# GpSimd sends the routed rows in pairs, with one tile's scatters between two pairs

## Chip, cores, metric

One core of a Trainium2 chip. The metric is the device time of one execution in microseconds.

## What is computed

A decoder layer over 64 x 64 = 4096 tokens of width 128: a state-space scan, a gated attention over a context, and a mixture of 8 experts with the top 2 taken, each followed by a residual and a layer norm. The last part is the one that the change concerns:

```python
logits = jnp.einsum('btd,de->bte', x, gate_w)
probs = jax.nn.softmax(logits, axis=-1)
expert_weights, expert_indices = jax.lax.top_k(probs, TOP_K)
expert_weights = expert_weights / expert_weights.sum(-1, keepdims=True)
for i in range(E):
    wi = jnp.where(expert_indices == i, expert_weights, 0.0).sum(-1)
    h = jax.nn.silu(jnp.einsum('btd,df->btf', x, w1[i])) * jnp.einsum('btd,df->btf', x, w3[i])
    out = out + jnp.einsum('btf,fd->btd', h, w2[i]) * wi[..., None]
```

## The kernel before

Tokens are handled in 8 chunks (`NCH`) of 512. The first half of the time is the scan over the chunks. Then come rounds: in round c, chunk c+1 is in the attention, chunk c in its normalisation, and chunk c-1 is routed (logits, top 2, ranks within the experts). Routing ends on VectorE with `idx`, the place of each row in `xg_dram`, a buffer in HBM with a region for each expert. VectorE then makes a table (`wide_table`) that says for the next tiles which expert and which rows they take.

**Rows.** In the following round GpSimd sends that chunk's rows to `xg_dram`: `send_rows`, eight indirect DMAs of 128 rows (two choices times four blocks), line 744. All rows of one chunk are called a batch here; batch c-2 is sent in round c. Even batches come from `x2r`, odd ones from `x2r_last`, and each kind counts on its own semaphore in `rows_sent`.

**Tiles.** An expert tile is 256 rows of one expert (tiles 0 to 24) or 128 rows (25 to 45, the late ones). For tile i:
- SP loads its rows (`load_x`, line 521, into `xin`, six buffers) and its expert's weights (`load_w`, line 528, 768 KB into `wslot`, four buffers).
- TensorE turns it (`turn_x`, line 1054), does the two up products (`up`, line 1071, into `pB` and `py`) and the down product (`down`, line 1084). A wide tile has two units, the halves of the hidden width; tile i+1 is turned within the last unit of tile i, and the down product of tile i comes after the first unit of tile i+1.
- ScalarE does the silu (line 1369) and weighs the rows with their share (`weigh`, line 1386, into `yt`, four buffers: it waits until the scatter of two wide tiles before has landed, `y_out`).
- VectorE multiplies the halves (`product_h`, line 1797).
- GpSimd scatters the weighed rows to `y2_dram` (`scatter`, line 753, two indirect DMAs for a wide tile), after `weigh`.

**Which tiles where.** From round 5 on (`BARE = 5`) each round has tiles, a first and a second group:

| round | first | second | rows that GpSimd sends |
|---|---|---|---|
| 5 | 0, 1 | 2, 3, 4 | batch 3 |
| 6 | 5, 6 | 7, 8 | batch 4 |
| 7 | 9, 10 | 11, 12 | batch 5 |
| 8 | 13, 14 | 15, 16 | batch 6 |
| last | 17 to 45 | | batch 7 |

`scatters` with tile i in its range issues the scatter of tile i-1, so that `scatters(first[0:1])` of round 6 is the scatter of tile 4.

**Who needs which rows.** `load_x` waits for a whole batch: tiles 5 to 8 for batch 3, tiles 9 to 12 for batch 4, 13 to 16 for batch 5, 17 to 20 for batch 6, the others for batch 7:

```python
sent = min(b, NCH - 1)
sp.wait_ge(rows_sent[sent % 2], 128 * (sent // 2 + 1))
```

SP works its queue in order: load of tile i, weights of tile i, load of tile i+1 and so on; `load_w` waits for the down product of tile i-4, `load_x` for the scatter of tile i-6. The first group of round c+1 is loaded after the second group of round c. Ahead of tiles 23 and 25 SP writes four regions of zeros each (`zero_rows`). Every engine's order is written out by hand; no scheduler moves anything.

Of the kernel before, what the change touches and what calls it, by code (L numbers as in the profile page):

```python
# [17 lines left out]
def decoder_layer(nc, x_T, ctx_tok, ctx_T, W_dtw, W_dt_T, b_dt, A_log, W_BC_T, Dp, ln_g, ln_b, W_out_T,  # L18
# [10 lines left out]
    NCH = T // CH  # L29
    TB = CH // P  # L30
# [6 lines left out]
    with ctx:  # L37
# [334 lines left out]
        BARE = 5  # L372
# [5 lines left out]
        def row_buffers(c):  # L378

            return (x2r_last, idx_last) if c % 2 else (x2r, idx)  # L380
# [23 lines left out]
        def first_tiles(c):  # L404

            if c == 5:
                return range(0, 2)
            return range(TB * (c - 5) + 1, TB * (c - 5) + 3) if c >= 6 else range(0)

        def second_tiles(c):  # L410

            if c == 5:
                return range(2, TB + 1)
            return range(TB * (c - 5) + 3, TB * (c - 4) + 1) if c >= 6 else range(0)
# [5 lines left out]
        LAST_TILES = range(second_tiles(NCH).stop, NTIL)  # L420
# [157 lines left out]
        def _(pool):  # L578
# [147 lines left out]
            def start_mask(c):  # L726

                if 2 <= c < BARE + 2:
                    pool.wait_ge(z2_done, c - 1)
                pool.wait_ge(maxima_loaded, 32 * c + 32)  # L730
                if c:
                    pool.wait_ge(D_done, c)
                nc.gpsimd.tensor_tensor(lmask.rearrange("p (m s) -> p m s", s=S), maskT[:].unsqueeze(1).to_broadcast(v16),  # L733
                                        mb.rearrange("p (m s) -> p m s", s=S), ALU.subtract).then_inc(causal_done, 1)

            def send_rows(c, k):

                if k == 0:
                    pool.wait_ge(rows_done, c + 1)
                    pool.wait_ge(idx_done, c + 1)  # L740
                rows, places = row_buffers(c)
                for b in range(TB):
                    m = k * TB + b
                    nc.gpsimd.indirect_dma_start(  # L744
                        out=xg_dram, out_offset=bass.IndirectOffsetOnAxis(ap=places[:, m:m + 1], axis=0),
                        in_=rows[:, k, b], in_offset=None).then_inc(rows_sent[c % 2], 16)

            def scatter(i):
                pool.wait_ge(y_cp, i + 1)
                pool.wait_ge(x_in[i % NX], 16 * (i // NX + 1))  # L750
                for a in range(halves(i)):
                    q = first_unit(i) + a
                    nc.gpsimd.indirect_dma_start(  # L753
                        out=y2_dram, out_offset=bass.IndirectOffsetOnAxis(ap=xin[:, i % NX, a, D:D + 1].bitcast(i32), axis=0),
                        in_=yt[:, q % 4], in_offset=None).then_inc(y_out[q % 4], 16)

            def scatters(tiles):
                for i in tiles:
                    if i >= 1:
                        scatter(i - 1)  # L760
# [1 line left out]
            start_mask(0)  # L762
            add_residual(NCH - 1)
            for c in range(-1, NCH + 1):
                first = first_tiles(c)
                if c >= 2:
                    send_rows(c - 2, 0)
                scatters(first[0:1])
                if c >= 2:
                    send_rows(c - 2, 1)  # L770
                scatters(first[1:])
                if c + 2 < NCH:
                    start_mask(c + 2)
                scatters(second_tiles(c))
            send_rows(NCH - 1, 0)
            scatters(LAST_TILES[0:1])
            send_rows(NCH - 1, 1)
            scatters(LAST_TILES[1:])
            scatter(NTIL - 1)

            for c in range(NCH):
# [1183 lines left out]
```

## Time and profile before

| | us |
|---|---|
| median of 3 runs | 667.32 |
| lowest, highest | 666.15, 671.91 |
| the profiled execution's own time | 664.37 |
| its span | 662.8 |

The span is what the profiler saw of the profiled execution, from its first to its last instruction; all rows below are on its clock. TensorE, VectorE, ScalarE and GpSimd run at once, each its own instructions in order. A row of a timeline has the start, the duration, the instruction, and in brackets the idle time just before it and what ended it. Line numbers are those of the kernel before. In the profile `y_dram` is the tensor `y2_dram`.

### The profile page before, as it was taken

The numbers are of one execution on the slowest core, as the hardware profiler recorded it, in microseconds if no ns is written. First come the engines' busy times: TensorE is split into PE (matmuls) and PEld (weight loads), VectorE is DVE, ScalarE is ACT, GpSimd is POOL, SyncE is SP. The second block draws the span as 40 slices with busy tenths as digits, with TensorE's granted clock in tenths as the row PEclk, the third lists the DMA queues.
The fourth block names the chain that finished last, engine by engine and source line by source line (L and its number), as shares of the span: only waits on it lengthen the run. The fifth ranks groups of instructions, "written<-read, shape, count | busy, mean of one in ns | idle before, by whom it ended". The sixth has DMA issues, their size and how long they took to land.

```text
span 662.8 us, 10788 instructions
## 1 busy us (share of the span) xinstructions
PE 532.4 (80%) x3387; PEld 377.6 (57%) x3387; DVE 427.2 (64%) x862; ACT 321.5 (49%) x727; POOL 370.1 (56%) x301
## 2 busy tenths in 40 slices
PE   2588999998899988897674699797996999999600
PEld 0234445353444544786564488686885888999600
DVE  1499989999999994168888765656646222222165
ACT  1464767768677645322222255454643233333327
POOL 1487979898897965311665533626375332423251
PEclk9999999999999989555555599898998899999955
DMA  5334334444544443444634947353536365889394
GB/s 157 129 129 162 129 128 170 166 153 152 177 138 167 172 163 68 88 82 65 107 87 81 230 169 214 101 172 106 199 118 242 113 190 183 287 296 314 123 269 112
DMA packets 83320, 104.51 MB, mean 158 GB/s; under 512 B 40785, under 2 KB 64593, under 8 KB 83137
## 3 DMA queue, kind: packets, MB, share of 16 engines
q1 hardware_dynamic: 74576, 90.99, 45.8%
q0 software_dynamic: 4320, 8.92, 4.0%
q10 hardware_dynamic: 4368, 3.93, 2.1%
q8 instruction: 27, 0.44, 0.3%
q14 instruction: 29, 0.23, 0.1%
HBM read 91.48 MB, written 12.34 MB: 157 GB/s over the span
## 4 chain that ended last, share of the span: by engine, by line
PE 34%; POOL 20%; issue 13%; DVE 13%; DMA 8%; ACT 3%; SPq 1%; POOLq 0%; ACTq 0%; DVEq 0%
POOL hc L646 13%; PE pB L1071 10%; PE pq L1084 6%; PE py L826 4%; PE pa L987 3%; PE py L1071 3%; DMA dx<-in_ctx_T 2%; DMA wslot<-in_expert_w 2%; POOL y_dram L753 2%; ACT x_all L1465 1%; PE pq L1054 1%; DMA x_all<-y_dram 1%; DMA y_dram<-dx,xin 1%; POOL xg_dram L744 1%; DMA Crep<-c_dram 1%
## 5 line engine op out<-in xcount | busy, mean ns | idle before, releaser
L646 POOL TENSOR_TENSOR hc<-h,Crep 128x1024 f32<-128x1024 f32 x64 | 149.5, 2353 | 16.2 <-DVE h L1515 14.8
L753 POOL DMA_INDIRECT y_dram<-dx,xin x71 | 68.9, 971 | 128.3 <-ACT dx L1386 119.1
L826 PE MATMUL py<-hc,ident 128*128 128x512 f32 x256 | 122.3, 606 | 8.0 <-POOL hc L646 8.0
L1071 PE MATMUL pB<-Crep,wslot 128*128 128x256 f32 (+1 forms) x556 | 113.8, 350 | 7.7 <-DVE Crep L1797 6.8
L1071 PEld LDWEIGHTS pB<-Crep,wslot 128*128 128x128 f32 x556 | 87.2, 199 | 23.2 <-DVE Crep L1797 10.8
L1506 DVE TENSOR_TENSOR u<-dx,pC 128x1024 f32<-128x1024 f32 x64 | 77.2, 1206 | 18.5 <-PE pC L815 18.3
L826 PEld LDWEIGHTS py<-hc,ident 128*128 128x128 f32 x256 | 47.5, 192 | 54.9 <-issue 38.7
L1515 DVE TENSOR_TENSOR_SCAN h<-pB,u 128x1024 f32<-128x1024 f32 x32 | 73.1, 2283 | 0.9 <-ACT pB L1204 0.6
L1515 DVE TENSOR_TENSOR_SCAN h<-pa,u 128x1024 f32<-128x1024 f32 x32 | 73.0, 2282 | 0.0
L1797 DVE TENSOR_TENSOR u<-u,pB 128x512 f32<-128x512 f32 x36 | 24.7, 687 | 71.1 <-PE pB L1071 62.0
L1797 DVE TENSOR_TENSOR Crep<-u,pB 128x512 f32<-128x512 f32 x35 | 24.0, 687 | 63.2 <-PE pB L1071 48.7
L1386 ACT ACTIVATE dx<-pq,xin 128x128 f32<-128x128 f32 x71 | 23.3, 365 | 68.1 <-PE pq L1084 68.1
L815 PE MATMUL pC<-bcs,sel 96*128 96x512 bf16 x128 | 39.0, 387 | 15.7 <-DVE u L1506 10.1
L1204 ACT ACTIVATE pa<-delta,Aneg 128x512 f32<-128x512 f32 x64 | 41.4, 679 | 20.3 <-DVE h L1515 18.5
L1204 ACT ACTIVATE pB<-delta,Aneg 128x512 f32<-128x512 f32 x64 | 41.3, 676 | 12.5 <-DVE h L1515 12.5
L987 PE MATMUL pa<-x1T_all,dx 32*64 32x64 f32 x512 | 32.5, 294 | 15.0 <-DVE h L1595 7.5
L744 POOL DMA_INDIRECT xg_dram<-x2r,idx x32 | 33.6, 1051 | 18.1 <-DVE idx L1741 9.6
L733 POOL TENSOR_TENSOR u<-maskT,h 128x1024 f32<-128x1024 f32 x8 | 18.8, 2348 | 43.6 <-DVE plog L1643 36.8
L744 POOL DMA_INDIRECT xg_dram<-x2r_last,idx_last x32 | 32.3, 1008 | 18.1 <-DVE idx_last L1741 9.6
L1071 PE MATMUL py<-Crep,wslot 128*128 128x256 f32 (+1 forms) x180 | 39.5, 353 | 1.1 <-DMA wslot<-in_expert_w 1.1
L987 PEld LDWEIGHTS pa<-x1T_all,dx 32*64 32x64 f32 x512 | 27.0, 197 | 21.8 <-issue 11.6
L1369 ACT ACTIVATE u<-pB 128x512 f32<-128x512 f32 x36 | 21.5, 597 | 34.7 <-PE pB L1071 34.6
(225 smaller groups left out, 947.5 us busy)
## 6 DMA issues: line engine op xcount, KB each, us to landing
wslot<-in_expert_w SPq DMA_DIRECT2D x46, 768.0 KB, 4.8
Crep<-c_dram SPq DMA_DIRECT2D x64, 512.0 KB, 3.7
h<-m_dram SPq DMA_DIRECT2D x16, 256.0 KB
xin<-xg_dram SPq DMA_DIRECT2D x25, 130.0 KB, 3.8
cT_st<-in_ctx_T SPq DMA_DIRECT2D x8, 256.0 KB, 4.0
dx<-in_ctx_T SPq DMA_DIRECT2D x8, 256.0 KB, 3.2
delta<-in_ctx_tok SPq DMA_DIRECT2D x32, 64.0 KB
hc<-y_dram SPq DMA_DIRECT2D x8, 256.0 KB, 8.4
```

What stands on the lines that cost most here:

```text
L646: nc.gpsimd.tensor_tensor(hc[:, K % 4], h[:, K % 3], Crep[:, K % 4].rearrange("p a t -> p (a t)"), ALU.mult).then_inc(hc_done, 1)
L744: nc.gpsimd.indirect_dma_start(out=xg_dram, out_offset=bass.IndirectOffsetOnAxis(ap=places[:, m:m + 1], axis=0), in_=rows[:, k, b], in_off ...
L753: nc.gpsimd.indirect_dma_start(out=y2_dram, out_offset=bass.IndirectOffsetOnAxis(ap=xin[:, i % NX, a, D:D + 1].bitcast(i32), axis=0), in_= ...
L815: last = nc.tensor.matmul(pC[:, i], sel[:, 2 * k + i], bcs[:, c % 2], start=True, stop=True)
L826: last = nc.tensor.matmul(py[:], ident[:], hc[:, K % 4, i * CH:(i + 1) * CH], start=False, stop=(K % STEPS == STEPS - 1 and i == 1))
L987: last = nc.tensor.matmul(pa[S * j:S * j + S, 0, s0:s0 + S], cTc[rows, t0:t0 + S], x1T_all[rows, c * CH + t0:c * CH + t0 + S], start=True, ...
L1071: last = nc.tensor.matmul(bank[:, o * a * P:(o + 1) * a * P], wslot[:, i % NW, stage * F + f * P:stage * F + (f + 1) * P], xgT[i % 2][:, 0 ...
L1084: last = nc.tensor.matmul(pq[:, PAIR + t * P:PAIR + (t + 1) * P], hs[i % 2][:, at:at + P], wslot[:, i % NW, 2 * F + f * D:2 * F + (f + 1) ...
L1204: last = nc.scalar.activation(bank[:, i], delta[:, c % 2], ACT.Exp, scale=Aneg[:, n:n + 1])
L1506: nc.vector.tensor_tensor(u[:, K % 3].rearrange("p (a t) -> p a t", a=2), dx[:, c % 2].unsqueeze(1).to_broadcast([P, 2, CH]), pC[:], ALU.m ...
L1515: nc.vector.tensor_tensor_scan(h[:, K % 3], bank[:].rearrange("p a t -> p (a t)"), u[:, K % 3], 0.0, ALU.mult, ALU.add).then_inc(h_done, 1)
L1797: nc.vector.tensor_tensor(hs[i % 2][:, k * F:(k + 1) * F], sil[:, n % 2], pB[:, 1], ALU.mult).then_inc(mul_done, 1)
```

## The change

Only GpSimd's order changes. `send_rows(c, lo, hi)` now sends the places lo to hi-1 of a batch. In rounds 2 to 4 all eight still go at once, ahead of `start_mask`. In rounds 5 to 8 they go in four pairs: two, the scatter of one tile, two, the scatter of the next, two, a third tile's scatter, two, and then the rest. In the last part two go, then the scatter of tile 16, two, the scatter of tile 17, and the last four. In round 5 the mask of chunk 7 (`start_mask`, line 733) comes after the third pair.

```diff
--- before.py
+++ after.py
@@ -733,14 +733,14 @@
                 nc.gpsimd.tensor_tensor(lmask.rearrange("p (m s) -> p m s", s=S), maskT[:].unsqueeze(1).to_broadcast(v16),
                                         mb.rearrange("p (m s) -> p m s", s=S), ALU.subtract).then_inc(causal_done, 1)
 
-            def send_rows(c, k):
-
-                if k == 0:
+            def send_rows(c, lo, hi):
+
+                if lo == 0:
                     pool.wait_ge(rows_done, c + 1)
                     pool.wait_ge(idx_done, c + 1)
                 rows, places = row_buffers(c)
-                for b in range(TB):
-                    m = k * TB + b
+                for m in range(lo, hi):
+                    k, b = m // TB, m % TB
                     nc.gpsimd.indirect_dma_start(
                         out=xg_dram, out_offset=bass.IndirectOffsetOnAxis(ap=places[:, m:m + 1], axis=0),
                         in_=rows[:, k, b], in_offset=None).then_inc(rows_sent[c % 2], 16)
@@ -762,20 +762,28 @@
             start_mask(0)
             add_residual(NCH - 1)
             for c in range(-1, NCH + 1):
-                first = first_tiles(c)
-                if c >= 2:
-                    send_rows(c - 2, 0)
-                scatters(first[0:1])
-                if c >= 2:
-                    send_rows(c - 2, 1)
-                scatters(first[1:])
-                if c + 2 < NCH:
+                first, second = first_tiles(c), second_tiles(c)
+                if c < BARE:
+                    if c >= 2:
+                        send_rows(c - 2, 0, 8)
                     start_mask(c + 2)
-                scatters(second_tiles(c))
-            send_rows(NCH - 1, 0)
+                else:
+                    send_rows(c - 2, 0, 2)
+                    scatters(first[0:1])
+                    send_rows(c - 2, 2, 4)
+                    scatters(first[1:])
+                    send_rows(c - 2, 4, 6)
+                    if c + 2 < NCH:
+                        start_mask(c + 2)
+                    scatters(second[0:1])
+                    send_rows(c - 2, 6, 8)
+                    scatters(second[1:])
+            send_rows(NCH - 1, 0, 2)
             scatters(LAST_TILES[0:1])
-            send_rows(NCH - 1, 1)
-            scatters(LAST_TILES[1:])
+            send_rows(NCH - 1, 2, 4)
+            scatters(LAST_TILES[1:2])
+            send_rows(NCH - 1, 4, 8)
+            scatters(LAST_TILES[2:])
             scatter(NTIL - 1)
 
             for c in range(NCH):
```

In round 6 GpSimd's queue stood like this before (`x_in4` is waited for by the scatter of tile 4, `x_in5` by that of tile 5, `x_in0` by that of tile 6; rows of L744 are the sends of batch 4):

```order
L744 DMA xg_dram<-x2r,idx 34688x130 [waits idx_done,rows_done]
L744 DMA xg_dram<-x2r,idx 34688x130 x3
L753 DMA y2_dram<-dx,xin 10112x128 [waits x_in4,y_cp]
L753 DMA y2_dram<-dx,xin 10112x128
L744 DMA xg_dram<-x2r,idx 34688x130 x4
L753 DMA y2_dram<-dx,xin 10112x128 [waits x_in5,y_cp]
L753 DMA y2_dram<-dx,xin 10112x128
L753 DMA y2_dram<-dx,xin 10112x128 [waits x_in0,y_cp]
L753 DMA y2_dram<-dx,xin 10112x128
```

And it stands like this now:

```order
L744 DMA xg_dram<-x2r,idx 34688x130 [waits idx_done,rows_done]
L744 DMA xg_dram<-x2r,idx 34688x130
L753 DMA y2_dram<-dx,xin 10112x128 [waits x_in4,y_cp]
L753 DMA y2_dram<-dx,xin 10112x128
L744 DMA xg_dram<-x2r,idx 34688x130 x2
L753 DMA y2_dram<-dx,xin 10112x128 [waits x_in5,y_cp]
L753 DMA y2_dram<-dx,xin 10112x128
L744 DMA xg_dram<-x2r,idx 34688x130 x2
L753 DMA y2_dram<-dx,xin 10112x128 [waits x_in0,y_cp]
L753 DMA y2_dram<-dx,xin 10112x128
L744 DMA xg_dram<-x2r,idx 34688x130 x2
```

The last two sends of the batch moved from behind the scatter of tile 4 to behind the scatter of tile 6; rounds 7 and 8 are alike.

At the beginning of the last part GpSimd's queue stood like this before (`x_in4` belongs to tile 16, `x_in5` to tile 17; L744 sends batch 7):

```order
L744 DMA xg_dram<-x2r_last,idx_last 34688x130 [waits idx_done,rows_done]
L744 DMA xg_dram<-x2r_last,idx_last 34688x130 x3
L753 DMA y2_dram<-dx,xin 10112x128 [waits x_in4,y_cp]
L753 DMA y2_dram<-dx,xin 10112x128
L744 DMA xg_dram<-x2r_last,idx_last 34688x130 x4
L753 DMA y2_dram<-dx,xin 10112x128 [waits x_in5,y_cp]
L753 DMA y2_dram<-dx,xin 10112x128
```

And it stands like this now (`x_in0` belongs to tile 18):

```order
L744 DMA xg_dram<-x2r_last,idx_last 34688x130 [waits idx_done,rows_done]
L744 DMA xg_dram<-x2r_last,idx_last 34688x130
L753 DMA y2_dram<-dx,xin 10112x128 [waits x_in4,y_cp]
L753 DMA y2_dram<-dx,xin 10112x128
L744 DMA xg_dram<-x2r_last,idx_last 34688x130 x2
L753 DMA y2_dram<-dx,xin 10112x128 [waits x_in5,y_cp]
L753 DMA y2_dram<-dx,xin 10112x128
L744 DMA xg_dram<-x2r_last,idx_last 34688x130 x4
L753 DMA y2_dram<-dx,xin 10112x128 [waits x_in0,y_cp]
L753 DMA y2_dram<-dx,xin 10112x128
```

The last four sends moved from ahead of the scatter of tile 17 to behind it.

## Rows read from the trace of the kernel before

**Rows 1.** The page: busy time of an engine, and the chain that ended last by engine
```profile
PE 532.4 (80%) x3387; PEld 377.6 (57%) x3387; DVE 427.2 (64%) x862; ACT 321.5 (49%) x727; POOL 370.1 (56%) x301
...
PE 34%; POOL 20%; issue 13%; DVE 13%; DMA 8%; ACT 3%; SPq 1%; POOLq 0%; ACTq 0%; DVEq 0%
```

**Rows 2.** Waits from 330 to 662 us: who waited for whom, us, times, longest
```profile
POOL y_dram L753 <- ACT dx L1386: 119.1, 41, 7.0
...
ACT dx L1386 <- PE pq L1084: 68.1, 40, 3.3
```

**Rows 3.** Waits of SP's queue from 376 to 530 us, same columns
```profile
SPq L376 <- DMA xg_dram<-x2r,idx: 21.6, 2, 11.2
```

**Rows 4.** Timeline of GpSimd, rounds 6 to the last: start, us, instruction, idle before
```profile
419.72 0.96 POOL L753 DMA_INDIRECT y_dram<-dx,xin  x1 [0.30 <-issue]
...
426.02 0.96 POOL L744 DMA_INDIRECT xg_dram<-x2r,idx  x1 [0.31 <-issue]
...
439.00 0.95 POOL L753 DMA_INDIRECT y_dram<-dx,xin  x1 [0.30 <-issue]
...
470.88 0.96 POOL L753 DMA_INDIRECT y_dram<-dx,xin  x1 [0.30 <-issue]
...
496.81 0.96 POOL L753 DMA_INDIRECT y_dram<-dx,xin  x1 [0.30 <-issue]
...
516.71 0.95 POOL L744 DMA_INDIRECT xg_dram<-x2r_last,idx_last  x1 [0.30 <-issue]
...
523.81 0.96 POOL L753 DMA_INDIRECT y_dram<-dx,xin  x1 [0.30 <-issue]
```

**Rows 5.** Timeline of SP's queue, same columns: loads of tiles 9 and 21
```profile
428.54 0.39 SPq L521 DMA_DIRECT2D xin<-xg_dram  x1
...
429.75 0.34 SPq L528 DMA_DIRECT2D wslot<-in_expert_w  x1
...
519.45 0.39 SPq L521 DMA_DIRECT2D xin<-xg_dram  x1
```

**Rows 6.** Timeline of TensorE, same columns
```profile
445.27 0.41 PE L1054 MATMUL pq<-ident,xin 128*128 128x128 f32 x2 [0.35 <-ACT dx L1386]
...
447.00 1.89 PE L1071 MATMUL pB<-Crep,wslot 128*128 128x256 f32 x8
...
454.33 1.03 PE L1026 MATMUL pC<-rw,Crep 128*128 128x8 f32 x8 [3.66 <-DVE Crep L1618]
...
476.02 0.41 PE L1054 MATMUL pq<-ident,xin 128*128 128x128 f32 x2 [0.35 <-ACT dx L1386]
...
477.74 1.89 PE L1071 MATMUL pB<-Crep,wslot 128*128 128x256 f32 x8
...
483.90 3.10 PE L1071 MATMUL pB<-Crep,wslot 128*128 128x256 f32 x12 [0.50 <-DVE Crep L1797]
...
501.44 0.38 PE L1054 MATMUL pq<-ident,xin 128*128 128x128 f32 x2
...
513.95 5.49 PE L1071 MATMUL pB<-Crep,wslot 128*128 128x256 f32 x12 [6.29 <-DVE Crep L1797]
...
534.09 0.41 PE L1054 MATMUL pq<-ident,xin 128*128 128x128 f32 x2
...
534.33 3.00 PE L1071 MATMUL pB<-Crep,wslot 128*128 128x256 f32 x12
```

**Rows 7.** Issue to landing, by tile: xin load at 463.44, xin and wslot from 420 to 560
```profile
DMA to landing us min/median/max: 2.3/2.3/2.3
...
DMA to landing us min/median/max: 1.9/3.8/5.1
...
DMA to landing us min/median/max: 4.1/4.6/5.8
```

**Rows 8.** Timeline of ScalarE: the weighing of tile 4
```profile
415.89 0.62 ACT L1386 ACTIVATE dx<-pq,xin 128x128 f32<-128x128 f32 x2 [2.05 <-PE pq L1084]
```

**Rows 9.** The stretch after a stall: engines' busy us (instructions), PEclk, DMA share, GB/s
```profile
454.30:457.50 3.20, 3.17 (x15) 2.73 (x16) 1.76 (x4) 0.87 (x2) 2.59 (x3) 0.65 0.29 104
```

## The prediction

> **What bounds the kernel now.** I read the page first. TensorE is busy for 80% of the span and holds the largest share of the chain that ended last [rows 1]; in the expert part the work follows TensorE from tile to tile, and the questions are what makes it wait and what GpSimd's order has to do with that. GpSimd's 20% of the chain is mostly the scan part, which the change does not touch, so I went to the waits of the second half. GpSimd's scatters idle 119.1 us, all of it until ScalarE has weighed a tile, and ScalarE's weighing in turn waits 40 times, and only for TensorE's down product [rows 2]. The reader is to see what is missing there: ScalarE never waits until a scatter has landed, though each weighing carries that wait for its buffer. A scatter that comes late costs nothing today.
>
> The other consumer of GpSimd's queue is SP. Twice between 376 and 530 us it stood still until rows of an even batch had landed, for up to 11.2 us [rows 3]; that is the wait in `load_x` for all eight sends of a batch. Nobody felt it, because the tile that was waited for lies a good way ahead. So the profile offers one place with no cost (late scatters) and one with a finite cushion (SP's wait for rows), and the change spends from the second to improve the first.
>
> **The cushion now.** The batches end just before the first tile that needs them: tile 9 needs batch 4, tile 13 batch 5, tile 17 batch 6, tile 21 batch 7. In round 6 the last send starts at 426.02 and lasts 0.96 [rows 4]; SP issues the load of tile 9 at 428.54, 1.56 after the send's end [rows 4, 5], and that tile's weights 1.21 later [rows 5]. TensorE turns tile 9 at 445.27 [rows 6], 16.7 us after the issue.
>
> **The change part by part.** No instruction is added or removed: still 64 sends and 71 scatters. Rounds 2 to 4 keep their order. In rounds 5 to 8 the batch now ends behind three tiles' scatters instead of one (round 5: two instead of none), and each scatter waits for its weighing. The last pair of round 6 stands behind the scatter of tile 6, a tile that TensorE finishes when it is already in tile 7; tile 9 is turned in the second half of tile 8. What is queued behind the waiting sends is everything SP does: load of tile 9, its weights, load of tile 10 and so on, in order.
>
> One step serves three boundaries. From the start S of the second scatter of the tile in question: 0.96 for it, then two sends of 0.30 gap and 0.96 each, so 3.48; 1.56 until SP issues; together S + 5.04. A tile load that SP issues after a pause landed 2.3 us after issue; the median of all is 3.8 and the longest 5.1; weights take 4.6 (4.1 to 5.8) [rows 7].
> - Tile 9. S = 439.00 [rows 4]: issue 444.04, landed 446.3. TensorE wanted it at 445.27 [rows 6]: 1.1 late. TensorE cannot go round it, and behind it stands the half product on which VectorE's routing and table wait, so the lateness passes on in full. Its weights land at 445.25 + 4.6 = 449.9, where TensorE wants them at 447.00 + 1.1 = 448.1; those 1.8 disappear in the 3.66 that it idles for VectorE before 454.33 [rows 6].
> - Tile 13. S = 470.88: issue 475.92, landed 478.2, wanted at 476.02: 2.2. Weights land at 477.13 + 4.6 = 481.7. From 477.74, where it starts on them, to 483.40 (483.90 less the 0.50 idle) TensorE has 5.66 of work [rows 6], which now ends at 487.4 instead of being released at 483.90. Here the weights set the price: 3.5.
> - Tile 17. S = 496.81: issue 501.85, landed 504.2, wanted at 501.44: 2.7. The weights hide behind the 6.29 that TensorE waits for the last table before 513.95 [rows 6].
> - Tile 21. Four sends follow the scatter of tile 17, S = 523.81: 0.96 + 4 x 1.26 ends at 529.8; here SP took 1.79 (517.66 to 519.45, [rows 4, 5]), issue 531.6, landed 533.9, in time for 534.09. The weights land at 532.8 + 4.6 = 537.4; they are wanted a third into the group at 534.33 (3.00 / 3 = 0.95, so 535.3): 2.1.
> - Tile 5. Its batch now ends behind tile 1's scatter, but it is needed only after tile 4, and SP has other loads in front of it: I take 0.
>
> Sum: 1.1 + 3.5 + 2.7 + 2.1 = 9.4 us. Each is a lateness relative to its own round, so they add.
>
> The scatters of tiles 4, 8, 12 and 16 come earlier. Tile 4 was weighed at 416.51 [rows 8] and its scatter left at 419.72, behind four sends [rows 4]; with two ahead it leaves at about 416.8, 2.9 earlier. Worth 0, covered by the missing wait in rows 2. The scatters of tiles that now have a pair ahead of them (6, 10, 14) lose nothing, since the pairs go while GpSimd waits for the weighing.
>
> **The clock.** After the 3.66 idle the granted clock was 0.65 of full over 3.2 us [rows 9], which loses 1.1; after the 6.29 the same twelve products took 5.49 where they take 3.00 at full clock, which loses 2.5; after the 0.50 stall 3.10 against 3.00 [rows 6]. The new stalls (1.1 to 2.7) lie between. At tile 13 two stalls, 2.2 and 2.0, come within 6 us; that is nearest to the 3.66, and I take 1.7 there, the middle of 1.1 and 2.5. Elsewhere 0; upper bound 2.5 at two of the others as well.
>
> By the Trainium skill, TensorE: Matmul & The Clock Gate, Why this matters for your kernels, only a long idle gap between bursts returns the array to its half clock. By that rule each of these stalls alone would leave the clock up, and the sum would be 9.4; the trace's 0.50 and 3.66 rows agree with it but show nothing between.
>
> Sum with the clock 11.1: 664.4 + 11.1 = 675.5 for the profiled execution. That execution (664.4, with a span of 662.8) was 2.9 under the median of 667.3; on the median it is 678.4, and I forecast 678.
>
> **Bounds.** Low side: shortest landings (1.9 for a tile, 4.1 for weights) give 0.7 + 3.0 + 2.3 + 1.6 = 7.6 with no clock loss, and if SP's load of tile 13 goes early by a share of the gain at its scatters, some 2 less: 5.6. High side: a tile landing of 3.8 and weights of 5.8, 2.6 + 4.7 + 4.2 + 3.3 = 14.8, plus clock 1.7 + 5.0: 21.5.
>
> A page prices the loads lower: DMA: Bandwidth & Descriptors, Anatomy of one DMA, of the Trainium skill gives 2.0 us plus bytes at 436 GB/s (a fit for GpSimd's DMAs); by it 768 KB of weights would take an estimated 3.8, tile 13 would cost 2.7 and tile 21 1.3, and the sum would be 9.5 with the clock. No weight load in this stretch landed under 4.1 [rows 7], so the trace does not agree.
>
> **Rivals.**
> 1. The late loads are absorbed. Against my sum speaks nothing but the size of cushions: if VectorE's half product reaches the table early enough, only tile 21 and a part of 13 count, some 4 us: 671. For it: TensorE waits 3.66 and 6.29 behind these places. Against it: those waits are themselves started by the product behind the late turn, so they move along.
> 2. Faster: the late scatters were on the path, through the weighing two tiles on, which needs their buffer. It decides once scatter and landing take over two tiles. Price: 2.9 four times, 11.6: 656. Against it: rows 2, no weighing ever waited for a landing.
> 3. Heavier: each new stall drops the clock and weights come late at every boundary, since the loads behind the late one crowd: 21.5, 689.
> 4. The order does what it says but SP's wait is met early, since the last pair goes while GpSimd idles and lands well before need: 0, 667. Against it: the issue of tile 9 moves from 428.5 to 444.0, 15.5 us, and with 2.3 for the landing that is more than the 16.7 between issue and turn [rows 5, 6].
>
> **How the numbers follow.** Forecast 0.62, rival 3 0.15, rival 1 0.13, rival 4 0.06, rival 2 0.04. The range takes rival 3 nearly whole and rival 1 in part: 669 to 688. A measurement here tells about 1% from no change; over 1% slower (above 674.0) are the forecast, rival 3 and 0.03 of rival 1: 0.80. Within 1%: the rest of 1 and rival 4: 0.16. Faster: 0.04.
>
> **What would show it.** Right: TensorE's turns of tiles 9, 13 and 17 idle for a DMA into xin, the first product of tile 13 or 21 for one into wslot; SP issues tile 9's load next to 444 and its wait for rows is above 25 us a round; ScalarE's weighing still waits for TensorE alone. Wrong: the three turns find their tile there, or the weighing had waited for y_dram.

## The result, and the profile after

Ten executions of each kernel side by side: the changed kernel has a median of 676.69 us (673.09 to 680.85), the kernel before 668.15 (665.81 to 671.91). The ratio is 1.0121 with a 95% interval of 1.0086 to 1.0156, so 8 us slower, with 6 to 10 inside the interval. The ratios here and below are of fast executions alone and are not the quotients of the two medians, from which they differ by up to 0.2%. Where a loss is given in us, it is by the ratio. The forecast was 678 us, in a range of 669 to 688. The profiled execution of the changed kernel took 677.9 us, its span is 676.3: 13.5 more than the profiled one of before, because that one lay 3.8 under the median of its ten and this one 1.2 above.

The page of the changed kernel, busy times and the chain that ended last by engine:

```profile
PE 536.7 (79%) x3387; PEld 381.2 (56%) x3387; DVE 427.2 (63%) x862; ACT 321.1 (47%) x727; POOL 368.9 (55%) x301
...
POOL 27%; PE 22%; issue 21%; DMA 10%; DVE 8%; ACT 3%; SPq 2%; POOLq 0%; ACTq 0%; DVEq 0%
```

Every engine's busy time stands within 5 us of what it was [rows 1]: the time went into waiting. In the chain GpSimd now has 27% where it had 20: the path runs through the sends of rows, which alone have 5% of it where they had 1.

Waits of SP's queue from 376 to 540 us (who waited for whom: us, times, longest):

```profile
SPq L376 <- DMA xg_dram<-x2r,idx: 44.2, 2, 26.0
...
SPq L376 <- DMA xg_dram<-x2r_last,idx_last: 42.8, 3, 20.3
```

SP waits 26.0 us for batch 4 where its longest wait was 11.2 [rows 3]; for the other batches it waits 20.3 or less. The loads of tiles 9, 13, 17 and 21 all come out late. On SP's queue (start, duration, instruction) the rows and the weights of tile 9, the rows of 13 and 17, the rows and the weights of 21:

```profile
444.94 0.39 SPq L521 DMA_DIRECT2D xin<-xg_dram  x1
...
446.14 0.34 SPq L528 DMA_DIRECT2D wslot<-in_expert_w  x1
...
476.26 0.39 SPq L521 DMA_DIRECT2D xin<-xg_dram  x1
...
507.76 0.39 SPq L521 DMA_DIRECT2D xin<-xg_dram  x1
...
539.78 0.39 SPq L521 DMA_DIRECT2D xin<-xg_dram  x1
...
540.98 0.87 SPq L528 DMA_DIRECT2D wslot<-in_expert_w  x1
```

GpSimd's first scatter for tile 4, its two for tile 6 and the last send of batch 4 show what the change moved and where tile 9's load comes from:

```profile
417.69 0.96 POOL L753 DMA_INDIRECT y_dram<-dx,xin  x1 [0.89 <-ACT dx L1394]
...
438.63 0.96 POOL L753 DMA_INDIRECT y_dram<-dx,xin  x1 [3.41 <-ACT dx L1394]
...
439.89 0.96 POOL L753 DMA_INDIRECT y_dram<-dx,xin  x1 [0.30 <-issue]
...
442.42 0.96 POOL L744 DMA_INDIRECT xg_dram<-x2r,idx  x1 [0.30 <-issue]
```

From the start of the second scatter of tile 6, at 439.89, to SP's issue it is 5.05 us; the prediction had 5.04. Tile 4's scatter leaves 2.9 us earlier, as predicted (417.69 less 0.89, by which this profile runs behind the one of before here, is 416.8). The waits from 376 to 560 us show who pays:

```profile
ACT dx L1394 <- PE pq L1092: 36.9, 16, 3.7
...
PE pq L1062 <- DMA xin<-xg_dram: 7.2, 4, 2.6
...
PE pB L1079 <- DMA wslot<-in_expert_w: 7.1, 4, 2.3
```

TensorE now waits four times for a tile's rows (7.2 us) and four times for weights (7.1 us), where before neither stood in this stretch. ScalarE's weighing still waits for TensorE alone, as in [rows 2]. TensorE's own timeline at the four places (idle before it in brackets; L1062 turns a tile, L1079 is an up product, L1092 a down product, L1034 the router's logits):

```profile
447.21 0.44 PE L1062 MATMUL pq<-ident,xin 128*128 128x128 f32 x2 [1.40 <-DMA xin<-xg_dram]
...
450.76 1.99 PE L1079 MATMUL pB<-Crep,wslot 128*128 128x256 f32 x8 [1.81 <-DMA wslot<-in_expert_w]
...
456.24 1.03 PE L1034 MATMUL pC<-rw,Crep 128*128 128x8 f32 x8 [1.71 <-DVE Crep L1626]
...
478.56 0.44 PE L1062 MATMUL pq<-ident,xin 128*128 128x128 f32 x2 [2.59 <-DMA xin<-xg_dram]
...
482.07 3.78 PE L1079 MATMUL pB<-Crep,wslot 128*128 128x256 f32 x8 [1.47 <-DMA wslot<-in_expert_w]
...
489.91 3.00 PE L1079 MATMUL pB<-Crep,wslot 128*128 128x256 f32 x12
...
510.16 0.44 PE L1062 MATMUL pq<-ident,xin 128*128 128x128 f32 x2 [2.65 <-DMA xin<-xg_dram]
...
510.43 1.76 PE L1079 MATMUL pB<-Crep,wslot 128*128 128x256 f32 x4
...
513.70 3.78 PE L1079 MATMUL pB<-Crep,wslot 128*128 128x256 f32 x8 [1.51 <-DMA wslot<-in_expert_w]
...
523.66 4.55 PE L1079 MATMUL pB<-Crep,wslot 128*128 128x256 f32 x12 [3.15 <-DVE Crep L1805]
...
543.08 0.44 PE L1062 MATMUL pq<-ident,xin 128*128 128x128 f32 x2 [0.56 <-DMA xin<-xg_dram]
...
546.72 2.44 PE L1079 MATMUL pB<-Crep,wslot 128*128 128x256 f32 x8 [2.33 <-DMA wslot<-in_expert_w]
...
548.95 3.19 PE L1092 MATMUL pq<-wslot,u 128*128 128x128 f32 x16
```

Two landings (issue to landing) that the sum rests on, the rows of tile 9 and the weights of tile 21:

```profile
DMA to landing us min/median/max: 2.2/2.2/2.2
...
DMA to landing us min/median/max: 5.7/5.7/5.7
```

And the clock after two of the stalls (columns as in [rows 9]; the third last is the granted clock, where 1.00 is the upper of its two levels, 2.4 GHz, and 0.50 the lower, 1.2 GHz). The first stretch follows TensorE's wait for VectorE in round 7, the second the two stalls at tile 13:

```profile
456.20:459.40 3.20, 3.08 (x18) 2.53 (x19) 1.77 (x4) 1.45 (x4) 2.29 (x4) 1.00 0.83 267
...
481.90:485.90 4.00, 3.83 (x10) 3.13 (x11) 3.14 (x17) 0.60 (x1) 1.91 (x2) 0.50 0.93 291
```

**Cost by place.** The first part of the kernel, which the change leaves alone, brings the profiled executions to tile 1 some 6 us apart, so spans of single profiles are poor evidence. I count between turns instead: the time from the turn of tile 8 to that of tile 12, from 12 to 16, 16 to 20 and 20 to 24, less the same in the kernel before (30.72, 25.93, 32.84 and 23.33 us, from turns at 438.77, 469.49, 495.42, 528.26 and 551.59). In the changed kernel the turns stand at 439.66, 469.80, 501.33, 536.63 and 564.62. All kernels of this study, in us (bold: TensorE waits there for the tile's rows, at tile 21 for its rows or its weights):

| kernel | tile 9 | tile 13 | tile 17 | tile 21 |
|---|---|---|---|---|
| changed, first profile | **-0.58** | **+5.60** | **+2.46** | **+4.66** |
| changed, again | **+1.02** | **+5.51** | **+2.60** | **+2.22** |
| only SP's wait added | **+0.86** | **+3.56** | **+0.65** | **+4.03** |
| last part put back | **-0.56** | **+5.08** | **+0.14** | 0.00 |
| rounds put back | +0.99 | +0.01 | -1.64 | **+2.04** |
| weights first | **+1.14** | **+3.00** | **+1.61** | +0.01 |
| batch ends behind two scatters | +0.95 | +0.20 | +0.12 | +0.01 |
| all eight at once | 0.00 | 0.00 | -0.06 | +0.02 |
| two, then six | +0.98 | 0.00 | -1.62 | 0.00 |
| hold tile 9 | **+1.07** | +0.02 | -0.57 | 0.00 |
| hold tile 13 | +1.08 | **+5.75** | -1.04 | +0.01 |
| hold tile 17 | +1.03 | +0.01 | **+0.31** | 0.00 |
| hold tile 21 | +1.07 | +0.02 | -1.59 | **+4.25** |

The four places add up to 12.1 us in the first profile of the changed kernel and to 11.4 in the second, where the ratios give 8 and 11.4: a single profile tells where the time goes better than how much it is.

The column of tile 9 has to be read in kinds. The profiles differ already ahead of it, in the time from the turn of tile 1 to that of tile 8: 56.4 us in the kernel before, all eight at once, the changed kernel's first profile and the last part put back; 57.8 in eight others; 58.6 and 58.7 in hold tile 9 and SP's wait alone. It is not the edits: the four holds and SP's wait alone are the kernel before up to there, and none of them is in its kind. In the first kind tile 9 reads 0.00 twice where it is punctual and -0.58 and -0.56 where it is late. In the second it reads 0.95 to 1.08 six times where it is punctual, and 1.02 and 1.14 where it is late. So within its kind a late tile 9 costs -0.6 or some 0.1 us, and not 1.1. In the third kind both are late, and nothing stands beside them. What makes the kinds is open.

### The profile page after: what moved, and what is told of

It is laid out like the page before. It is cut to its first block, busy times and chain, and to the rows that moved or that the text cites. A ratio compares the mean times of both kernels' runs of the same rounds, so it can differ in the third digit from the quotient of the medians.

```text
span 676.3 us, 10788 instructions
## 1 busy us (share of the span) xinstructions
PE 536.7 (79%) x3387; PEld 381.2 (56%) x3387; DVE 427.2 (63%) x862; ACT 321.1 (47%) x727; POOL 368.9 (55%) x301
## 4 chain that ended last, share of the span: by engine, by line
POOL 27%; PE 22%; issue 21%; DMA 10%; DVE 8%; ACT 3%; SPq 2%; POOLq 0%; ACTq 0%; DVEq 0%
POOL hc L646 13%; POOL y_dram L753 5%; PE pB L1079 5%; POOL xg_dram L744 5%; PE py L834 4%; PE pa L995 3%; PE pq L1092 3%; DMA dx<-in_ctx_T 2%; DMA wslot<-in_expert_w 2%; ACT x_all L1473 1%; PE py L1079 1%; DMA xg_dram<-x2r,idx 1%; DMA y_dram<-dx,xin 1%; DMA x_all<-y_dram 1%; DMA Crep<-c_dram 1%
## 5 line engine op out<-in xcount | busy, mean ns | idle before, releaser
L834 PE MATMUL py<-hc,ident 128*128 128x512 f32 x256 | 120.8, 599 | 8.0 <-POOL hc L646 8.0
L1079 PE MATMUL pB<-Crep,wslot 128*128 128x256 f32 (+1 forms) x556 | 116.9, 356 | 11.3 <-DMA wslot<-in_expert_w 8.0
L1079 PEld LDWEIGHTS pB<-Crep,wslot 128*128 128x128 f32 x556 | 88.5, 201 | 28.3 <-DMA wslot<-in_expert_w 10.3
L744 POOL DMA_INDIRECT xg_dram<-x2r_last,idx_last x32 | 32.2, 1005 | 22.8 <-DVE idx_last L1749 14.2
L744 POOL DMA_INDIRECT xg_dram<-x2r,idx x32 | 32.6, 1020 | 20.4 <-DVE idx L1749 11.8
L1079 PE MATMUL py<-Crep,wslot 128*128 128x256 f32 (+1 forms) x180 | 38.9, 349 | 1.4 <-DMA wslot<-in_expert_w 1.4
```

Source lines behind the costliest of these rows:

```text
L744: nc.gpsimd.indirect_dma_start(out=xg_dram, out_offset=bass.IndirectOffsetOnAxis(ap=places[:, m:m + 1], axis=0), in_=rows[:, k, b], in_off ...
L834: last = nc.tensor.matmul(py[:], ident[:], hc[:, K % 4, i * CH:(i + 1) * CH], start=False, stop=(K % STEPS == STEPS - 1 and i == 1))
L1079: last = nc.tensor.matmul(bank[:, o * a * P:(o + 1) * a * P], wslot[:, i % NW, stage * F + f * P:stage * F + (f + 1) * P], xgT[i % 2][:, 0 ...
```

## The experiments

My theory was that GpSimd's order matters only through the four late loads, and that these loads cost by place. The rivals were that alternating sends and scatters costs by itself, and that late scatters are on the path.

**Last part put back.** The changed kernel with this edit:

```diff
-            send_rows(NCH - 1, 0, 2)
+            send_rows(NCH - 1, 0, 4)
             scatters(LAST_TILES[0:1])
-            send_rows(NCH - 1, 2, 4)
-            scatters(LAST_TILES[1:2])
             send_rows(NCH - 1, 4, 8)
-            scatters(LAST_TILES[2:])
+            scatters(LAST_TILES[1:])
```

> The changed kernel with only its last part put back (four sends, scatter of tile 16, four sends, scatter of tile 17). Theory (late loads, summed over the places where a batch ends): the profile after puts tile 21 at 4.7 us of the shift, so this kernel is 4.7 faster than the changed one, some 4 to 7 us slower than before, and TensorE no longer idles for the weights of tile 21. Rival (the alternation of sends and scatters costs by itself, wherever it is): a fifth of the extra alternations goes, so 1.5 faster than the changed one, about 7 slower than before.

Measured: 672.21 us against 666.76, ratio 1.0083 (1.0052 to 1.0114), 5.5 us slower. The loss at tile 21 is gone (0.00 in the table), and with it TensorE's wait for its weights. Tiles 9 and 13 read as before, and tile 17 reads 0.14 instead of 2.46 though its waits for rows and weights are there (2.69 and 2.27). The time falls in the theory's 4 to 7, but the interval, 3.5 to 7.6 us, holds the rival's 7 as well: the profile speaks for the theory here, and the median does not choose.

**Rounds put back.** The changed kernel with rounds 5 to 8 as before, and only the last part in its new order:

```diff
                 else:
-                    send_rows(c - 2, 0, 2)
+                    send_rows(c - 2, 0, 4)
                     scatters(first[0:1])
-                    send_rows(c - 2, 2, 4)
+                    send_rows(c - 2, 4, 8)
                     scatters(first[1:])
-                    send_rows(c - 2, 4, 6)
                     if c + 2 < NCH:
                         start_mask(c + 2)
-                    scatters(second[0:1])
-                    send_rows(c - 2, 6, 8)
-                    scatters(second[1:])
+                    scatters(second)
```

> The changed kernel with rounds 5 to 8 put back and only the last part changed. Theory: tile 21 alone stays late, 3 to 5 us slower than before, all of it between the turns of tiles 20 and 22. Rival (alternation costs by itself): one of five parts is left, under 2 us.

Measured: 666.60 against 666.76, ratio 0.9982 (0.9957 to 1.0008). The median misses the theory's 3 to 5 us and falls on the side of the rival, under 2 us. The profile shows the late weights of tile 21 all the same, with TensorE's idle time before tile 21's up products:

```profile
537.81 1.99 PE L1076 MATMUL pB<-Crep,wslot 128*128 128x256 f32 x8 [2.00 <-DMA wslot<-in_expert_w]
```

In the table that is 2.04 at tile 21. I took this miss as a question and held tile 21 alone later (below).

**SP's wait alone.** The kernel before, GpSimd untouched:

```diff
+                if i in (9, 13, 17):
+                    sp.wait_ge(up1_done, 2 * i)
+                if i == 21:
+                    sp.wait_ge(up3_done, 2 * i - 1)
                 close_wait(sp)
                 sp.dma_start(xin[:, i % NX, 0:a], xg_dram[ds(row, a * P), :].rearrange("(a p) r -> p a r", p=P)).then_inc(x_in[i % NX], 16)
```

> The kernel before with GpSimd's order untouched, where SP holds the loads of tiles 9, 13 and 17 until TensorE has done the first up product of the tile ahead's second unit, and that of tile 21 until the second up product of tile 20's first unit: the moments at which the changed kernel issues them. Theory: the order of GpSimd matters only through these four issues, so the time is that of the changed kernel, 8 to 13 us slower than before, with turns late by 1, 2.2, 2.7 and at most 1 us. Rival (alternation, or later scatters): 0 to 3 us slower, since no scatter moves.

Measured: 676.51 against 666.76, ratio 1.0125 (1.0075 to 1.0176), where the changed kernel had 1.0121. Holding four loads, with every send and every scatter in its old place in GpSimd's order, makes a loss as large as the whole; the second measurement of the changed kernel, 1.0171 (below), lies in this interval too. The holds are not quite the changed kernel's lateness: TensorE idles 2.57, 2.61 and 2.93 us for the rows of tiles 9, 13 and 17, where it idled 1.40, 2.59 and 2.65. Waits from 376 to 560 us in its profile:

```profile
PE pq L1058 <- DMA xin<-xg_dram: 8.1, 3, 2.9
...
PE pB L1075 <- DMA wslot<-in_expert_w: 5.5, 4, 2.3
```

This is the run that decides: the rival of the alternation needed at most 3 us here.

**Weights first.** The changed kernel, where SP loads the weights of the four tiles ahead of their rows:

```diff
             def load_w(i):
+                sp.wait_ge(tab_done, batch_of(i) - 1)
...
                 for i in tiles:
-                    load_x(i)
-                    load_w(i)
+                    if i in (9, 13, 17, 21):
+                        load_w(i)
+                        load_x(i)
+                    else:
+                        load_x(i)
+                        load_w(i)
```

> The changed kernel, but for tiles 9, 13, 17 and 21 SP loads the weights ahead of the rows, so the weights no longer stand behind the wait for the batch. Theory: the turns stay late (1.4, 2.6, 2.7, 0.6 us), the idle times for weights go; tile 13 costs about 2.5 instead of 5.6, tile 21 about 0.6 instead of 4.7, tile 17 stays at 2.5: 4 to 7 us slower than before. Rival (the turns alone make the cost, weights hide): no change against the changed kernel, 8 to 9 slower than before. Rival (alternation costs by itself): the same, 8 to 9 slower.

Measured: 673.22 against 666.76, ratio 1.0103 (1.0054 to 1.0152), 6.9 us slower. That is in the theory's 4 to 7, but the interval, 3.6 to 10.1, still holds the rivals' 8 to 9. By place it is clearer: tile 13 falls from 5.6 to 3.0, below its value in every other late profile, and tile 21 from 4.7 to 0.01; tile 17 reads 1.61, inside the spread of the late ones. TensorE around tile 13 in this kernel (L1067 turns it, L1084 is an up product):

```profile
480.34 0.44 PE L1067 MATMUL pq<-ident,xin 128*128 128x128 f32 x2 [2.58 <-DMA xin<-xg_dram]
...
480.62 1.44 PE L1084 MATMUL pB<-Crep,wslot 128*128 128x256 f32 x4
...
482.70 2.79 PE L1084 MATMUL pB<-Crep,wslot 128*128 128x256 f32 x8
...
489.09 2.99 PE L1084 MATMUL pB<-Crep,wslot 128*128 128x256 f32 x12
```

The turn idles 2.58 as in the changed kernel, but no wait for weights follows it: the products run on at once.

**Batch ends behind two scatters.** The changed kernel's rounds with one less scatter inside the batch, and the last part as before:

```diff
                     scatters(first[1:])
-                    send_rows(c - 2, 4, 6)
+                    send_rows(c - 2, 4, 8)
                     if c + 2 < NCH:
                         start_mask(c + 2)
-                    scatters(second[0:1])
-                    send_rows(c - 2, 6, 8)
-                    scatters(second[1:])
+                    scatters(second)
```

> The changed kernel, but the last four sends of a batch go together behind the second scatter (two sends, scatter, two sends, scatter, four sends, then the third and fourth scatter), and the last part is as before. There are still three alternations more than none in each round, but the batch ends one tile earlier. Theory (late loads): SP issues tile 9 near 438 and tile 13 near 473 on the clock of before, turns are in time, the weights of tile 13 at most 0.7 late: 0 to 1.5 us slower than before. Rival (alternating sends and scatters costs): about half of the changed kernel's 8.5.

Measured: 667.54 against 666.32, ratio 1.0028 (1.0004 to 1.0051), 1.9 us slower with 0.3 to 3.4 inside. That is a little over the expected 0 to 1.5, most of which lies inside the interval; half of 8.5 does not. Tile 13 loses 0.20, and no turn of tiles 9 to 21 idles for a DMA; only the products of tiles 13 and 17 wait for their weights, 0.70, as expected, and 1.44. Sends in pairs cost at most 3.4 us as long as the batch ends a tile earlier.

**All eight at once.** Against the kernel before, which has its first four sends ahead of the first scatter; the last part likewise:

```diff
-                    send_rows(c - 2, 0, 4)
-                    scatters(first[0:1])
-                    send_rows(c - 2, 4, 8)
-                    scatters(first[1:])
+                    send_rows(c - 2, 0, 8)
+                    scatters(first)
```

> All eight sends of every batch at once, ahead of every scatter of the round: the scatters of tiles 4, 8, 12 and 16 leave some 4 us later than before, the next ones too; batches end 2.5 us earlier than before. Theory: late scatters cost nothing and an early batch gains nothing: within 1.5 us of before. Rival (scatters are on the path through the weighing two tiles on): 4 us in each of four places, 10 to 16 slower.

Measured: 667.33 against 666.32, ratio 1.0003 (0.9980 to 1.0026). On GpSimd the first send of batch 4 and, eight sends later, the first scatter of tile 4:

```profile
418.54 0.96 POOL L744 DMA_INDIRECT xg_dram<-x2r,idx  x1 [1.46 <-DVE idx L1740]
...
429.63 0.96 POOL L753 DMA_INDIRECT y_dram<-dx,xin  x1 [0.30 <-issue]
```

The scatter starts 11.1 us after the first send, where before it was 6.0 (413.68 to 419.72). Yet the weighing of the tiles to come waits for TensorE as ever, and for no landing:

```profile
ACT dx L1385 <- PE pq L1083: 36.6, 17, 3.2
```

So the relief that the change buys, a scatter that leaves 2.9 us earlier, is worth nothing that shows: leaving 5.1 later costs at most 1.7 us in all four rounds and the last part together.

**Two, then six.** The gain without the lateness, again against the order of before and the same in the last part:

```diff
-                    send_rows(c - 2, 0, 4)
+                    send_rows(c - 2, 0, 2)
                     scatters(first[0:1])
-                    send_rows(c - 2, 4, 8)
+                    send_rows(c - 2, 2, 8)
                     scatters(first[1:])
```

> Two sends, the first scatter, then six sends, in rounds 5 to 8 and in the last part: the first scatter leaves 2.9 us earlier than before, and the batch still ends behind one scatter as before. Theory: within 1.5 us of before. Rival (what the change was worth on the side of the scatters, without the lateness): up to 11 us faster.

Measured: 667.49 against 666.32, ratio 1.0010 (0.9984 to 1.0035). At most 1.1 us faster inside the interval, where the rival had up to 11, which closes it from its other side.

**The changed kernel again.**

> The changed kernel as it is, for the spread between chips and between executions: 6 to 11 us slower than before, the same idle times for tiles 9, 13, 17 and 21 as in its first profile within 0.5 us each, but the loss at tiles 13 and 17 different by up to 2 us, since the clock after a stall comes back after differing times.

Measured: 678.55 against 666.32, ratio 1.0171 (1.0138 to 1.0203), 11.4 us slower, a little beyond the 11 expected. The two measurements of the same kernel, 1.0121 and 1.0171, overlap only from 1.0138 to 1.0156; between the profiles the place of tile 21 differs by 2.4 and that of tile 9 by 1.6, tiles 13 and 17 by 0.1. My guess of the places that vary was wrong.

At tile 9 this profile shows what the first one alone would hide. TensorE waits as it did there (1.41 for the rows, 1.77 for the weights, 1.74 for VectorE before the logits), but the clock falls after the logits, to a granted 0.68 from 458.30 to 461.50, where it was 1.00:

```profile
458.35 1.03 PE L1034 MATMUL pC<-rw,Crep 128*128 128x8 f32 x8 [1.74 <-DVE Crep L1626]
459.24 1.88 PE L1079 MATMUL py<-Crep,wslot 128*128 128x256 f32 x4
...
461.33 3.75 PE L1079 MATMUL pB<-Crep,wslot 128*128 128x256 f32 x12
```

**One tile held at a time.** The kernel before with the wait of the third experiment for one tile only, four kernels:

```diff
+                if i == 9:
+                    sp.wait_ge(up1_done, 2 * i)
                 close_wait(sp)
```

> The kernel before with SP holding the load of tile 9 alone until the first up product of tile 8's second unit. Theory: the turn of tile 9 is 1.1 to 1.4 us late, but TensorE's wait for VectorE before the logits shrinks and the clock stays up: between 1 faster and 1 slower than before. Rival (lateness passes on in full, as the prediction had it): 1.1 slower; by the profile, tile 12 turns 1.1 later than in before, counted from tile 8.

> The same for tile 13 alone. Theory: turn 2.2 to 2.6 late, weights late, clock at half for the products of tile 13: 5 to 5.6 us slower by the profile, 4 to 6 by the median. Rival (only the lateness of the weights, 3.5).

> The same for tile 17 alone. Theory: the table starts 2.7 later, and the half clock after VectorE's wait is partly spent earlier: 0.5 to 2.7 us slower. Rival (weights late too, 4 or more).

> The same for tile 21 alone, held until the second up product of tile 20's first unit. Theory (the weights of tile 21 come late and nothing behind covers it): in the profile tile 24 turns 2.0 to 4.7 later than in before, counted from tile 20, and the median is 2 to 4.7 slower. Rival (the late part gives it back, as the median of the kernel with only its last part changed suggests, which was 1.2 faster with an interval up to 0.5 slower): the profile shows the lateness, the median none, within 1 us.

| held | median, before | ratio (95%) | us by the ratio | at its place in the profile |
|---|---|---|---|---|
| tile 9 | 669.25, 667.75 | 1.0031 (1.0003 to 1.0059) | 2.1 | +1.07 |
| tile 13 | 672.93, 667.75 | 1.0076 (1.0045 to 1.0106) | 5.1 | +5.75 |
| tile 17 | 670.47, 667.75 | 1.0032 (1.0011 to 1.0054) | 2.1 | +0.31 |
| tile 21 | 671.92, 668.82 | 1.0041 (1.0008 to 1.0073) | 2.7 | +4.25 |

Tiles 13, 17 and 21 came out inside what was expected of them. The rival at tile 17, weights late too and 4 us or more, had the weights right (TensorE waits 2.17 for them) and the cost wrong. Tile 13 alone is the largest single cost, and its profile shows the turn waiting for rows and the product for weights (waits from 376 to 560 us):

```profile
PE pq L1056 <- DMA xin<-xg_dram: 2.6, 1, 2.6
...
PE pB L1073 <- DMA wslot<-in_expert_w: 1.7, 1, 1.7
```

Tile 9 needs a closer look. In this profile its turn was held longer than in the changed kernel, 2.67 against 1.40, and the clock did fall: the eight up products took 3.78 where they took 1.89 before [rows 6]. TensorE's wait for VectorE before the logits took up most of this, 0.25 left of 3.66. The logits still start 2.67 later than before, counted from the turn of tile 8, and the full clock behind them gives 1.6 of that back by tile 12 (L1056 is the turn, L1073 the up products, L1028 the logits):

```profile
454.68 0.44 PE L1056 MATMUL pq<-ident,xin 128*128 128x128 f32 x2 [2.67 <-DMA xin<-xg_dram]
...
457.96 3.78 PE L1073 MATMUL pB<-Crep,wslot 128*128 128x256 f32 x8 [0.74 <-DMA wslot<-in_expert_w]
...
464.09 1.03 PE L1028 MATMUL pC<-rw,Crep 128*128 128x8 f32 x8 [0.25 <-DVE Crep L1620]
```

The place reads +1.07, and so it does (0.95 to 1.08) in six other kernels that leave tile 9 alone. The mean over the six profiles where it is late is 0.49, over the eight where it is not, the kernel before among them, 0.76. By the medians of the hold it is 2.1 us, with 0.2 to 3.9 inside the interval: that misses the expected 1 faster to 1 slower, leaves zero out and does not exclude the 1.1 of the prediction. With a turn that is held longer than in the changed kernel, this run bounds tile 9 only from above.

Tile 21 alone costs 2.7 us by the ratio, 0.5 to 4.9 inside, so its interval leaves out the zero that the kernel with only its last part changed showed in its median. The up products of tile 21 in this kernel:

```profile
544.39 2.80 PE L1073 MATMUL pB<-Crep,wslot 128*128 128x256 f32 x8 [2.50 <-DMA wslot<-in_expert_w]
```

They wait 2.50 here and 2.00 there; the eight products then take 2.80 here and 1.99 there. That 4.25 stand at the place here and 2.04 there is more the clock than the lateness.

## Why the prediction was right, and where its steps were off

**Which side bounds.** Right: late scatters cost nothing, and SP's wait for the batch is where the change takes effect. The four holds together (1.0125) and the two kernels with other scatter times (1.0003 and 1.0010) show both halves separately. Of the signs named, one held only in part: SP's wait for rows was above 25 us in round 6 (26.0), and 20.3 or less in the others.

**The common step, S + 5.04.** Right at tile 9 with 5.05, at tile 13 with 5.07 (471.19 to 476.26) and at tile 17 with 5.04 (502.72 to 507.76). At tile 5, taken as 0, no wait came up: its turn keeps the distance of its neighbours, 0.89. The turn of tile 9 was 1.05 late on the round's own clock (447.21 against 445.27 + 0.89, the shift of tile 8), predicted 1.1; its rows landed in 2.2 after issue, predicted 2.3.

**Tile 9, +1.1.** The step that failed is "the lateness passes on in full". Turn, half product and logits did pass it on: the logits start at 456.24, 1.02 later than 454.33 + 0.89. The weights were 1.81 late, predicted 1.8, and went into TensorE's wait before the logits, as predicted: it idles 1.71 there instead of 3.66 [rows 6]. But behind the logits the lateness did not last. In the first profile the granted clock is 1.00 in the next 3.2 us instead of 0.65 [rows 9], and by tile 12 the lateness was gone and 0.58 more with it. In the second the clock fell there too, but after the logits: they took 1.03, where in the punctual kernels of the same kind, here hold tile 13, they take 1.85, and by tile 12 it was where those are. In the kernel with weights first the logits were as late and the wait before them was not even shorter, and the lateness was gone by tile 12 all the same:

```profile
455.20 1.85 PE L1028 MATMUL pC<-rw,Crep 128*128 128x8 f32 x8 [3.67 <-DVE Crep L1620]
...
456.44 1.14 PE L1039 MATMUL pC<-rw,Crep 128*128 128x8 f32 x8 [3.85 <-DVE Crep L1631]
```

I had priced only the clock that a stall loses, and not that the slow stretch behind a wait can lose less when the work comes to it later.

**Tile 13, 3.5 and 1.7 of clock.** Right in mechanism and nearly in size. The turn was 2.2 late (478.56 against 476.02 and the shift of 0.31). The weights, issued at 477.46, landed 4.6 later at 482.06, worked out as 481.7 before the shift, and the products began at 482.07. From there to the next unit's product at 489.91 it took 7.84 us where the work of before took 5.66, so 2.2 of clock instead of 1.7, and 5.6 in all instead of 5.2. The second stall, which the prediction put at 2.0 though its own numbers give 1.8 (481.7 less 477.74 and 2.2), was 1.47. Five late profiles give 3.56 to 5.75, mean 5.1; the hold alone 5.1 by its ratio.

**Tile 17, +2.7.** The turn was 2.8 late. After it the half product ran at a lower clock (1.76 for four where twelve take 3.00), which made VectorE's product later still. The weights were late too, 1.51 of waiting, and hid as predicted: of the 6.29 before the twelve products 3.15 were left. In return the twelve products after the table took 4.55 instead of 5.49. Net 2.46. The mean of the six late profiles is 1.30, of the eight others -0.80, so 2.1, and the hold's ratio says 2.1 too (0.7 to 3.6 inside its interval): the term was some 0.6 too large, most likely for the same reason as at tile 9, though profiles of this place differ by more than that.

**Tile 21, +2.1.** Too small; the slip in it, 3.00 / 3 put as 0.95, moves it by 0.05 only. The rows landed in 3.3 and not 2.3, which cost 0.56 of idle time at the turn, and the weights, issued at 540.98 in an issue of 0.87, took 5.7 and not 4.6: products began at 546.72, 3.1 late. At a lowered clock the next two groups took 2.44 and 3.19 where two thirds of 3.00 and 1.95 are usual, another 1.6. Together 4.66. Five late profiles give 2.04 to 4.66, mean 3.4. The bounds had 3.3 without clock. The 2.04 is lateness alone, at a granted 1.00 from 537.80 to 541.40 in the kernel with its rounds put back; the rest up to 4.66 is the later landing and the clock, which the prediction put at 0 here.

**The sum.** By the means of the places -0.3 + 5.1 + 2.1 + 3.4 = 10.3 against the 11.1 of the forecast, with 8 and 11.4 us in the two measurements. Tile 9 too large by about 1 or more and tile 21 too small by 1.3 nearly cancelled: the total is better than its terms, and that part is luck.

**The rules.** The Trainium skill, TensorE: Matmul & The Clock Gate, Why this matters for your kernels, warns of long idle gaps between matmul bursts, after which the array is back at half clock; the prediction read it so that shorter gaps leave the clock up. Tile 9 in the first profile agrees: stalls of 1.40, 1.81 and 1.71 us and a clock of 1.00. The second profile does not: 1.41, 1.77 and 1.74 us, and 0.68 after the last. Nor does tile 13: idle times of 2.59 and 1.47 us with a little work between, each shorter than the 3.66 after which the clock had fallen before, and the next stretch was granted 0.50 [window 481.90:485.90]. Nor does tile 21 held alone: one wait of 2.50 us, and 0.67 from 544.40 to 549.60. The measurement decides, and the sum with the clock was the better one. The Trainium skill, DMA: Bandwidth & Descriptors, Anatomy of one DMA, made an estimated 3.8 us of the weights' landing, by its fit for GpSimd's DMAs; the trace has 4.6 at tile 9 and 5.7 at tile 21, and does not agree.

**What stays open.** What tile 9 costs in the median: the profiles say nothing or less, the hold says 2.1 us with 0.2 to 3.9 inside. And why the kernel with only its last part changed has a median no slower than before (interval to 0.5 us slower), while its profile shows 2.04 at tile 21 and the hold of tile 21 costs 2.7 in the median. Half a us of that is the hold itself, which is longer (2.50 against 2.00). The kernel with only its last part changed also sends the scatter of tile 16 earlier, but two, then six did the same in the last part and gained nothing that shows. The four holds add to 0.0180 where the kernel with all four has 1.0125; the intervals are wide enough for both to be true, and no run settles it.

## What to carry to other kernels

A stream of sends that another queue waits for as a whole is finished only with its last piece; spreading it between other work moves that last piece behind whatever the work waits for. Before interleaving, measure the cushion from the end of the batch to its first consumer and add up the waits that the last piece will stand behind. Where an in-order queue holds a late load, the loads behind it may cost more than the one that waits: put first what doesn't depend on it.

## What the runs showed of the hardware that was not expected

Lateness is not additive through TensorE's clock. A wait for VectorE of 3.66 us was followed by 3.2 us at a granted 0.65; the same place with 1.71 of waiting ran at 1.00, and the shorter wait gave back more than the lateness that had shortened it.

The same waits do not always bring the same clock. One and the same kernel had 1.00 after 1.40, 1.81 and 1.71 us of waiting in one execution and 0.68 after 1.41, 1.77 and 1.74 in another. Single waits of 2.00 and 2.50 us at tile 21 were followed by 1.00 and 0.67. At the table of round 8 the twelve products after the same wait of 6.29 us took 5.49 in the kernel before and 4.25 in the kernel with its rounds put back: the slow stretch after a wait ends at differing times from one profile to the next, and places that no edit touches differ by 1 to 1.6 us. What decides it, no run here shows.
